# Gate magnitude in two PSUM banks, in halves of 1024 columns, with the first gate rounding on GpSimd

## What was changed

GpSimd rounds gate row 0 too, in two halves of 1024 columns, ahead of rows 1 to 5. The magnitude is written to PSUM banks 0 and 1 (1024 columns, one buffer) instead of in place, half a row at a time, and the product reads it from there, half a row at a time. The order of sigmoid, magnitude, product, rounding and `u_out` on ScalarE and VectorE is another. The key products go to banks 2 and 3, the broadcast maximum (`largest`, `scale_of`) to bank 4, and TensorE waits for the evictions of the up units in these banks.

```diff
+        HALF = (slice(0, N // 2), slice(N // 2, N))
+        magnitude = ps[:, 0:2, :].rearrange("p b c -> p (b c)")
...
             pool.wait_ge(s_g, 1)
+            for c in HALF:
+                nc.gpsimd.tensor_scalar(g[:, 0, c], g[:, 0, c], sg[:, 1:2], MAGIC, ALU.mult, ALU.add).then_inc(g_rnd, 1)
             for m in range(1, KF):
                 nc.gpsimd.tensor_scalar(g[:, m, :], g[:, m, :], sg[:, 1:2], MAGIC, ALU.mult, ALU.add).then_inc(g_rnd, 1)
...
-            def g_product(m):
-                dve.wait_ge(g_abs, m + 1)
+            def g_product(m, c):
+                n = 2 * m + c
+                dve.wait_ge(g_abs, n + 1)
                 dve.wait_ge(g_sq, m + 1)
-                nc.vector.tensor_tensor_reduce(g[:, m, :], g[:, m, :], low16(sig[:, m % 2, :], U16), 1.0, 0.0,
-                                               ALU.mult, ALU.max, amx[:, 40 + m:41 + m]).then_inc(g_prod, 1)
-
-
-            dve.wait_ge(s_g, 1)
-            nc.vector.tensor_scalar(g[:, 0, :], g[:, 0, :], sg[:, 1:2], MAGIC, ALU.mult, ALU.add).then_inc(g_rnd0, 1)
+                nc.vector.tensor_tensor_reduce(g[:, m, HALF[c]], magnitude, low_half(sig[:, m % 2, HALF[c]], U16), 1.0, 0.0,
+                                               ALU.mult, ALU.max, amx[:, 36 + n:37 + n]).then_inc(g_prod, 1)
+
+
             units = [(j, h) for j in range(NCH) for h in range(KF // 2)]
             u_out(*units.pop(0))
+            g_sround(0)
             for m in range(KF):
-                g_sround(m)
-                u_out(*units.pop(0))
-                g_product(m)
+                g_product(m, 0)
                 if units:
                     u_out(*units.pop(0))
+                g_product(m, 1)
+                if units:
+                    u_out(*units.pop(0))
+                if m < KF - 1:
+                    g_sround(m + 1)
...
             def g_sigmoid(m):
-                if m == 0:
-                    act.wait_ge(g_rnd0, 1)
-                else:
-                    act.wait_ge(g_rnd, m)
+                act.wait_ge(g_rnd, m + 2)
                 if m >= 2:
-                    act.wait_ge(g_prod, m - 1)
+                    act.wait_ge(g_prod, 2 * m - 2)
                 nc.scalar.activation(sig[:, m % 2, :], low16(g[:, m, :], I16), ACT.Sigmoid, scale=sg[:, 0:1]).then_inc(g_sig, 1)

-            def g_magnitude(m):
-                act.wait_ge(g_sig, m + 1)
-                nc.scalar.activation(g[:, m, :], g[:, m, :], ACT.Abs, bias=nmagic[:]).then_inc(g_abs, 1)
+            def g_magnitude(m, c):
+                if 2 * m + c > 0:
+                    act.wait_ge(g_prod, 2 * m + c)
+                nc.scalar.activation(magnitude, g[:, m, HALF[c]], ACT.Abs, bias=nmagic[:]).then_inc(g_abs, 1)

             units = [(j, h) for j in range(NCH) for h in range(KF // 2)]
             u_out(*units.pop(0))
+            g_sigmoid(0)
             for m in range(KF):
-                g_sigmoid(m)
-                u_out(*units.pop(0))
-                g_magnitude(m)
+                g_magnitude(m, 0)
+                if units:
+                    u_out(*units.pop(0))
+                g_magnitude(m, 1)
+                if m < KF - 1:
+                    g_sigmoid(m + 1)
                 if units:
                     u_out(*units.pop(0))
...
-            nc.scalar.copy(kwc, bank2(0)).then_inc(kw_ready, 1)
-            nc.scalar.copy(brow, ps[:, 1, 0:S]).then_inc(kw_ready, 1)
+            nc.scalar.copy(kwc, bank2(2)).then_inc(kw_ready, 1)
+            nc.scalar.copy(brow, ps[:, 3, 0:S]).then_inc(kw_ready, 1)
...
             pe.wait_ge(kw_cent, 1 + KD)
+            pe.wait_ge(u_ev, NCH * KF // 2 - 2)
...
+            pe.wait_ge(u_ev, NCH * KF // 2)
+            largest(3, 2, 1, 4)
```

More of the change, by code:

```diff
@@ L219, in gated_block_kernel @@
         u_mm = sem("u_mm"); u_ev = sem("u_ev"); u_red = sem("u_red")
-        g_rnd = sem("g_rnd"); g_rnd0 = sem("g_rnd0"); g_sig = sem("g_sig"); g_sq = sem("g_sq"); g_abs = sem("g_abs"); g_prod = sem("g_prod")
+        g_rnd = sem("g_rnd"); g_sig = sem("g_sig"); g_sq = sem("g_sq"); g_abs = sem("g_abs"); g_prod = sem("g_prod")
         p_rnd = sem("p_rnd"); u_rnd = sem("u_rnd"); o_prod = sem("o_prod"); o_own = sem("o_own"); sgn_ready = sem("sgn_ready")
@@ L736, in g_sround @@
                     .then_inc(g_sq, 1)
-            def g_product(m):
-                dve.wait_ge(g_abs, m + 1)
+            def g_product(m, c):
+                n = 2 * m + c
+                dve.wait_ge(g_abs, n + 1)
                 dve.wait_ge(g_sq, m + 1)
-                nc.vector.tensor_tensor_reduce(g[:, m, :], g[:, m, :], low16(sig[:, m % 2, :], U16), 1.0, 0.0,
-                                               ALU.mult, ALU.max, amx[:, 40 + m:41 + m]).then_inc(g_prod, 1)
-            dve.wait_ge(s_g, 1)
-            nc.vector.tensor_scalar(g[:, 0, :], g[:, 0, :], sg[:, 1:2], MAGIC, ALU.mult, ALU.add).then_inc(g_rnd0, 1)
+                nc.vector.tensor_tensor_reduce(g[:, m, HALF[c]], magnitude, low_half(sig[:, m % 2, HALF[c]], U16), 1.0, 0.0,
+                                               ALU.mult, ALU.max, amx[:, 36 + n:37 + n]).then_inc(g_prod, 1)
             units = [(j, h) for j in range(NCH) for h in range(KF // 2)]
             u_out(*units.pop(0))
+            g_sround(0)
             for m in range(KF):
-                g_sround(m)
-                u_out(*units.pop(0))
-                g_product(m)
+                g_product(m, 0)
                 if units:
                     u_out(*units.pop(0))
+                g_product(m, 1)
[3 more added lines that the diff above has]
+                    g_sround(m + 1)
             dve.wait_ge(u_red, NCH * KF // 2)
-            dve.wait_ge(g_prod, KF)
+            dve.wait_ge(g_prod, 2 * KF)
             nc.vector.tensor_reduce(pmax[:, 1:2], amx[:, 24:24 + NCH * KF // 2], AX.X, ALU.max)
-            nc.vector.tensor_reduce(pmax[:, 2:3], amx[:, 40:40 + KF], AX.X, ALU.max).then_inc(mx_part, 1)
+            nc.vector.tensor_reduce(pmax[:, 2:3], amx[:, 36:36 + 2 * KF], AX.X, ALU.max).then_inc(mx_part, 1)
             for i in range(2):
-                scale_of(ssp[:, i:i + 1], 3, 2, i * P, scm[:, i:i + 1].to_broadcast([P, P]), 1.0)
+                scale_of(ssp[:, i:i + 1], 3, 4, i * P, scm[:, i:i + 1].to_broadcast([P, P]), 1.0)
             after()
@@ L1139, in _ @@
             act.wait_ge(kw_mm, 1)
-            act.wait_ge(g_prod, KF)
-            nc.scalar.copy(kwc, bank2(0)).then_inc(kw_ready, 1)
-            nc.scalar.copy(brow, ps[:, 1, 0:S]).then_inc(kw_ready, 1)
+            act.wait_ge(g_prod, 2 * KF)
+            nc.scalar.copy(kwc, bank2(2)).then_inc(kw_ready, 1)
+            nc.scalar.copy(brow, ps[:, 3, 0:S]).then_inc(kw_ready, 1)
             act.wait_ge(kw_ready, 2)
@@ L1424, in _ @@
             pe.wait_ge(kw_cent, 1 + KD)
+            pe.wait_ge(u_ev, NCH * KF // 2 - 2)
             for h in range(2):
                 for k in range(KD):
-                    ins = mm(bank2(0)[:, h, :], w1x[:, k, h * P:(h + 1) * P], keysT[:, k, :], start=(k == 0), stop=(k == KD - 1),
+                    ins = mm(bank2(2)[:, h, :], w1x[:, k, h * P:(h + 1) * P], keysT[:, k, :], start=(k == 0), stop=(k == KD - 1),
                              skip_group_check=True)
             for k in range(KD):
-                ins = mm(ps[:, 1, 0:S], b1x[:, k:k + 1].to_broadcast([P, P]), keysT[:, k, :], start=(k == 0), stop=(k == KD - 1),
+                ins = mm(ps[:, 3, 0:S], b1x[:, k:k + 1].to_broadcast([P, P]), keysT[:, k, :], start=(k == 0), stop=(k == KD - 1),
                          skip_group_check=True)
             ins.then_inc(kw_mm, 1)
-            largest(3, 2, 1, 2)
+            pe.wait_ge(u_ev, NCH * KF // 2)
+            largest(3, 2, 1, 4)
             pe.wait_ge(o_prod, 4)
```

## The program it belongs to

```python
x = act_qdq(x)                          # symmetric 16-bit grid, scale from the largest magnitude
up = act_qdq(x @ lpbq_dequant(w_up).T)
gate = act_qdq(x @ lpbq_dequant(w_gate).T)
sig = fixed_qdq_u16(jax.nn.sigmoid(gate))
gate = act_qdq(gate * sig)              # its scale needs the largest |gate * sig| of all rows
o = act_qdq(gate * up)
return o @ lpbq_dequant(w_down).T
```

## Baseline

| what | value |
|---|---|
| median of 3 runs (lowest to highest) | 255.74 us (255.42 to 267.64) |
| the profiled execution: its own time, its span | 254.41 us, 252.6 us (core 2) |
| spans of the 8 cores | 248.3 to 252.6 us |
| PE, DVE, ACT, POOL busy, share of the span | 80%, 73%, 56%, 49% |
| granted TensorE clock, core 2, mean | 0.905 |
| last maximum of the gate products starts (line 759) | 139.14 us |

### One profiled run, no edit

How to read it: one execution, slowest core, us unless ns; L and a number is a source line. 1 busy time by engine, 2 the same in 40 slices (tenths; PEclk the granted TensorE clock), 3 DMA queues, 4 the chain that set the end, 5 groups by cost and what they waited for, 6 DMA issues and landing times.

```text
span 252.6 us, 3139 instructions; the slowest of 8 cores (248.3 to 252.6 us)
## 1 busy us (share of the span) xinstructions
PE 201.9 (80%) x1054; PEld 168.8 (67%) x1054; DVE 183.3 (73%) x395; ACT 142.4 (56%) x258; POOL 124.0 (49%) x117
## 2 busy tenths in 40 slices
PE   0597694289999999999917157498699999989994
PEld 0496482178788877888805057377577697979994
DVE  0594799789997547999999598835746365785565
ACT  2175467448798656999991797403016336045551
POOL 5178355600648007991000699600299945664341
PEclk9999797569999999999986858779869999999999
DMA  4999530000000000000059970000000120000001
GB/s 145 327 276 305 168 104 1 0 0 0 3 0 0 3 0 1 0 0 3 0 133 334 335 279 0 0 3 0 1 0 0 65 83 0 3 0 0 4 0 42
DMA packets 7183, 16.52 MB, mean 65 GB/s; under 512 B 2264, under 2 KB 4864, under 8 KB 6656
## 3 DMA queue, kind: packets, MB, share of 16 engines
q1 hardware_dynamic: 6864, 16.32, 20.4%
q10 hardware_dynamic: 304, 0.01, 0.1%
HBM read 15.28 MB, written 1.05 MB: 65 GB/s over the span
## 4 chain that ended last, share of the span: by engine, by line
PE 38%; DVE 32%; DMA 9%; issue 7%; ACT 6%; POOL 5%; SPq 2%; DVEq 0%; POOLq 0%; ACTq 0%
PE ps L1223 17%; DMA gbuf<-in_L_ffn_w_gate 9%; DVE gbuf L741 6%; DVE sigbuf L735 4%; PE ps L1449 3%; ACT ps L1148 3%; PE ps L1236 3%; POOL w2l L473 3%; DVE amx L718 2%; DVE ubuf L772 2%; DVE sigbuf L560 2%; PE ps L1499 2%; DVE sigbuf L650 1%; POOL rs L364 1%; DVE wabs L504 1%
## 5 line engine op out<-in xcount | busy, mean ns | idle before, releaser
L1223 PE MATMUL ps<-xqh,wTh 128*128 128x512 f32 x94 | 37.6, 400 | 0.0
L1223 PE MATMUL ps<-xql,wTh 128*128 128x512 f32 x94 | 36.7, 391 | 0.0
L1223 PE MATMUL ps<-xqh,wTl 128*128 128x512 f32 x94 | 36.6, 390 | 0.0
L1236 PE MATMUL ps<-ones,ident 128*128 128x128 f32 x138 | 20.9, 314 | 8.0 <-DVE amx L772 8.0
L1236 PEld LDWEIGHTS ps<-ones,ident 128*128 128x128 f32 x138 | 20.0, 228 | 8.7 <-DVE amx L772 8.2
L430 POOL TENSOR_SCALAR ubuf<-ubuf,cup 128x1536 f32<-128x1536 f32 (+2 forms) x9 | 12.5, 1417 | 26.7 <-DVE cup L765 26.7
L660 DVE TENSOR_REDUCE amx<-gbuf 128x1 f32<-128x512 f32 x24 | 15.7, 681 | 8.4 <-ACT gbuf L1065 8.4
L424 POOL TENSOR_SCALAR gbuf<-gbuf,sg 128x2048 f32<-128x2048 f32 x5 | 13.9, 2801 | 15.1 <-DVE sg L725 15.1
L1223 PEld LDWEIGHTS ps<-xql,wTh 128*128 128x128 f32 x94 | 17.6, 188 | 3.8
L1223 PEld LDWEIGHTS ps<-xqh,wTh 128*128 128x128 f32 x94 | 17.7, 188 | 3.4
L1223 PEld LDWEIGHTS ps<-xqh,wTl 128*128 128x128 f32 x94 | 17.7, 188 | 3.3
(11 more groups left out here) (318 smaller groups left out, 565.4 us busy)
## 6 DMA issues: line engine op xcount, KB each, us to landing
xwbuf<-in_L_ffn_ff_w SPq DMA_DIRECT2D x2, 2048.0 KB, 19.2
x<-in_x SPq DMA_DIRECT2D x4, 512.0 KB, 10.6
ubuf<-in_ctxT SPq DMA_DIRECT2D x2, 1024.0 KB, 15.3
xwbuf<-in_L_ffn_q_w SPq DMA_DIRECT2D x1, 1024.0 KB, 8.6
xwbuf<-in_L_ffn_o_w SPq DMA_DIRECT2D x1, 1024.0 KB, 10.9
gbuf<-in_L_ffn_w_gate SPq DMA_DIRECT2D x1, 768.0 KB, 21.7
ubuf<-in_L_ffn_w_up SPq DMA_DIRECT2D x1, 768.0 KB, 19.8
ubuf<-in_L_ffn_w_down SPq DMA_DIRECT2D x1, 768.0 KB, 24.2
```

What stands on the lines that cost most here:

```text
L1223: ins = mm(out_, w[w_], v[v_], start=start and n == 0, stop=stop and n == 2, skip_group_check=True)
L1236: mm(ps[:, bank_, 0:P], ident[:], ones[:], start=True, stop=True, skip_group_check=True)
```

## Timing with the edit

Slower: a run takes 3.4% more time than it did.

The kernel takes 264.5 us (median of 4 runs, 264.25 to 272.42) against 256.01 us for the kernel before on the same chip (4 runs). The ratio is 1.034, 95% interval 1.031 to 1.036: slower by some 8.5 us. In some executions cores of one die or of both run at a lower granted clock and the time is some per cent longer (272.42 us here, with 0.862 to 0.867 on four of the cores); the ratios and their intervals leave such executions out, the medians in us do not.

The account below looks back on a forecast made before the run. VectorE was taken to bound the stage at 5.6 us a gate row; a loop of 7.65 us a row ends it near 147.4 instead of 139.0, some 8 us later, less 1: 263.0 us, range 259.5 to 266.5.

Parts of the forecast that it names:

- VectorE bounded the stage, and ScalarE nearly: Between about 96 and 139 us: VectorE works without idle time, about 5.6 us a gate row; ScalarE needs nearly the same.
- the loop of product half, magnitude half, sigmoid, eviction, reduction and rounding: Gate rows after the change: VectorE and ScalarE wait in turn, 7.65 us a row against 5.6, VectorE idle about 1.8.
- moving the first rounding to GpSimd gains almost nothing: Head of the stage: GpSimd needs 2.8 us for the row, so the first sigmoid still starts near 99.3 us.
- the second rounding loses some 1.5 us beside GpSimd: Early in the stage on VectorE: a second rounding beside GpSimd adds some 1.5 us.
- the sum: Whole stage: first product near 104.1, five loops 38.2, second rounding 1.5, last operations 3.6; ends near 147.4 instead of 139.0.
- products from PSUM stay clear of GpSimd: VectorE's products in the stage: 2.27 us instead of up to 4.08 us beside GpSimd.
- Taking 1 us off the sum: At the end of the forecast: 1 us off the some 8 us of loss, as roundings may overlap GpSimd less.
- all of the loss reaches the end, and TensorE doesn't bound: Behind the stage: all waits for the last maximum, some 8 us; TensorE, three bank pairs ahead, should not bound it.

## Looking back

### Why the prediction held, and where its sum was off

The main cause of the slower time, shown: the magnitude has one buffer, so its second half waits for the product of the first, and the order on the two engines makes the next sigmoid, up eviction, reduction and rounding follow from that. The loop takes 7.75 us a gate row, where the kernel before took 5.6 and the work of either engine in halves takes some 5.9. So the stage takes 54.1 us instead of 44.3. With the second half put in place in SBUF, which takes that one wait away, the row falls to 5.92 us and the kernel to 1.006 times the kernel before; with all magnitudes in place in SBUF and the wait kept, the row stays at 7.75 us and the kernel at 1.044 times.

- **That VectorE bounded the stage, and ScalarE nearly.** Right: 5.6 us a row with no idle time before, and ScalarE's row took 5.6 as well. The 2.27 us given beside the starts is the product's length; from its start to the next start it is 2.20.
- **That the loop of product half, magnitude half, sigmoid, eviction, reduction and rounding costs 7.65 us a row.** Right, 0.1 us low: 7.75 measured (the rounding 0.2 us more, the sigmoid 0.1 less), with 1.6 us of idle VectorE forecast as 1.8. Five rows grew from 31.2 to 41.2 us. The order is part of it: with eviction and sigmoid swapped on ScalarE the row took 6.63 us and the kernel 1.015 times the kernel before.
- **That moving the first rounding to GpSimd gains almost nothing.** Off by 0.5 us for the sigmoid: 0.3 us earlier was forecast, and it started 2.57 us after the scale instead of 3.40, 0.8 us earlier. The step took 2.8 us a row from the mean of five GpSimd instructions, three of which VectorE had held up (2.0, 3.0, 2.0, 3.0 and 4.0 us); with VectorE idle the row took 2.28 us. As an only change, though, it measured 1.000 times the kernel before: the time went back into a later rounding, which met GpSimd's work.
- **That the second rounding loses some 1.5 us beside GpSimd.** Too low: it took 3.13 us instead of 1.22, 1.9 us more, and the first loop also held a 0.5 us sign extraction of ScalarE that the sum left out; together 10.17 us instead of 7.75. It met the multiply behind GpSimd's roundings and not the roundings themselves.
- **That products from PSUM stay clear of GpSimd.** Right: the two halves that ran while GpSimd was at work took 1.23 and 1.22 us, no more than the ten that ran after it. The Trainium skill, page "SBUF — State Buffer", section "Who interferes with whom", says that a VectorE instruction with two SBUF inputs contends with a GpSimd instruction that reads SBUF, and one with a single SBUF input, outside the two-port modes, doesn't. The traces agree: with both inputs in SBUF the same two halves took 2.79 and 1.69 us beside GpSimd.
- **Taking 1 us off the sum, as roundings might overlap GpSimd less.** This was the wrong way. The stage grew by 9.8 us against 8.4 in the sum: of the 1.4 us between them 0.4 lie in the second rounding, 0.5 in the sign extraction and 0.5 in five loops of 7.75 instead of 7.65. The time grew by 8.5 us on the medians and by 10.0 in the profiled executions; the forecast of 263.0 us was 1.5 below 264.5. That it came this near is in part luck: against the profiled executions the forecast growth was some 2.7 us short.
- **That all of the loss reaches the end, and TensorE doesn't bound.** Right. TensorE waited 8.1 us for evictions, and not at all in the kernel before, but from the broadcast maximum to the end the cores took 110.9 us against 111.2. On one core of the eight, not the slowest, TensorE came to the broadcast 0.9 us late, as it was still at the next layer's key products.

### What to carry to other kernels

When engines that go through their work in order hand results to and fro, follow the loop: start at the reuse of a buffer and add start to start until you are back at it. If that exceeds the busiest engine's work per turn, both engines idle, though neither has much more to do; here 7.75 against 5.9 us. Breaking one wait gave nearly all of it back (5.92 us a row), and swapping two instructions about half (6.63 us); products that stay clear of GpSimd were worth about 1% of the time and could not pay for the loop.

### What the runs showed of the hardware

- A VectorE operation that met GpSimd's work ended about its own length after the GpSimd instruction under way had ended, as if it had waited for that one; this doesn't hold for products that read PSUM (1.23 us beside GpSimd). A rounding that started 1.1 us into GpSimd's multiply took 3.13 us and ended 1.09 us after it; one that started 0.2 us into it took 4.06 us and ended 1.09 us after it; the whole-row product of the kernel before, with both inputs in SBUF, took 4.08 us and ended 2.15 us after it. Undisturbed they take 1.21 and 2.27 us. The eight cores agree within 0.03 us.
- GpSimd paid as well: its rounding of 128x2048 took 2.0 us by itself, 3.0 us when a rounding of VectorE had waited for the instruction ahead of it, and 4.0 us behind a whole-row product. Its multiply of 128x1536 took 3.1, 4.1 and 5.2 us in the same three cases. Each slowed the other.
- A magnitude half into PSUM and one in place both held ScalarE for about 1.05 us from start to start, and with GpSimd quiet a product half took the same 1.22 us from either place: PSUM cost nothing here.
